# Attention block: probabilities divided before their transposition, values with heads on partitions, half-length tap waves, new instruction orders

**Profile.** The page is one execution under the profiler, slowest core; times in us unless marked ns, Lnnn a source line. Parts: engine busy times, 40 slices in busy tenths (PEclk is TensorE's granted clock), DMA queues, the critical chain, the costliest instruction groups (busy, mean ns, idle before and its releaser), DMA issues.

```text
span 253.1 us, 6610 instructions; the slowest of 8 cores (249.1 to 253.1 us)
## 1 busy us (share of the span) xinstructions
PE 228.4 (90%) x2266; PEld 181.7 (72%) x2266; DVE 155.3 (61%) x372; ACT 146.4 (58%) x330; POOL 172.8 (68%) x168
## 2 busy tenths in 40 slices
PE   8999989999899988999989999699899999898574
PEld 3399547767777767787868888487678688777564
DVE  1702827469485787948857882985479497652421
ACT  2021005117275758888787885879496868586220
POOL 1809386989969999956992994699369859960210
PEclk9977998599999999999999999999999999999955
DMA  4996300000121021003101120202001020040000
GB/s 116 233 262 169 126 10 3 0 1 5 30 51 42 12 55 29 0 13 76 26 10 45 27 50 14 53 3 51 4 3 31 19 63 1 13 108 0 15 19 21
DMA packets 13705, 11.42 MB, mean 45 GB/s; under 512 B 6845, under 2 KB 10858, under 8 KB 13674
## 3 DMA queue, kind: packets, MB, share of 16 engines
q1 hardware_dynamic: 13674, 11.00, 17.8%
HBM read 5.70 MB, written 0.52 MB: 25 GB/s over the span
## 4 chain that ended last, share of the span: by engine, by line
PE 57%; POOL 12%; issue 9%; ACT 7%; DVE 7%; DMA 4%; SPq 2%; POOLq 0%; DVEq 0%; ACTq 0%
PE p_qk L375 6%; PE p_qk L588 6%; PE p_v L375 5%; PE p_s L419 5%; POOL rn L1186 5%; PE p_small L616 4%; PE p_s L563 4%; PE p_t L375 4%; PE p_small L659 3%; ACT pS L751 3%; PE p_v L607 2%; POOL qk L1169 2%; PE p_t L579 2%; PE p_t L572 2%; PE p_t L538 2%
## 5 line engine op out<-in xcount | busy, mean ns | idle before, releaser
L1186 POOL TENSOR_TENSOR rn<-ss,minus_half 128x16 f32<-128x16 f32 x16 | 46.6, 2911 | 8.8 <-DVE ss L989 7.8
L751 ACT ACTIVATE pS<-p_s,nmax 128x128 f32<-128x128 f32 x128 | 35.8, 387 | 8.1 <-DVE nmax L993 7.7
L1169 POOL TENSOR_TENSOR qk<-t,rn 128x512 f32<-128x512 f32 x32 | 32.8, 1044 | 1.2 <-POOL rn L1186 1.0
L375 PE MATMUL p_qk<-wqkv,hT 128*128 128x512 f32 x96 | 29.0, 425 | 2.6 <-issue 2.1
L959 DVE TENSOR_TENSOR t<-p_qk,tab 128x512 f32<-128x512 f32 x32 | 21.9, 686 | 10.4 <-ACT sq L713 6.0
L1159 POOL TENSOR_TENSOR t<-t 128x512 f32<-128x512 f32 x16 | 20.5, 1280 | 8.0 <-DVE t L963 8.0
L993 DVE TENSOR_REDUCE nmax<-p_s 128x4 f32<-128x512 f32 x32 | 21.0, 685 | 7.0 <-PE p_s L563 6.9
L419 PE MATMUL p_s<-minus_half 128*16 128x256 f32 x96 | 24.1, 405 | 0.9 <-POOL minus_half L1090 0.9
L1164 POOL TENSOR_TENSOR t<-t 128x512 f32<-128x512 f32 x16 | 20.4, 1278 | 4.2 <-DVE t L963 4.1
L1190 POOL TENSOR_TENSOR mrs<-mrs,minus_half 128x2 f32<-128x2 f32 x8 | 5.6, 705 | 25.3 <-DVE mnm L1044 25.1
L375 PEld LDWEIGHTS p_qk<-wqkv,hT 128*128 128x128 f32 x96 | 17.1, 197 | 7.1 <-issue 4.2
(11 more groups left out here) (116 smaller groups left out, 524.3 us busy)
## 6 DMA issues: line engine op xcount, KB each, us to landing
Vs<-V SPq DMA_DIRECT2D x28, 130.0 KB, 2.4
wqkv_in<-in_wqkv_dram SPq DMA_DIRECT2D x2, 768.0 KB, 7.9
w_in<-in_w_dram SPq DMA_DIRECT2D x2, 341.0 KB, 8.6
x<-in_x_dram SPq DMA_DIRECT2D x4, 128.0 KB, 11.4
wave<-in_wave_dram SPq DMA_DIRECT2D x1, 512.0 KB, 4.4
back<-in_back_dram SPq DMA_DIRECT2D x1, 512.0 KB, 5.7
tab<-in_rope_dram SPq DMA_DIRECT2D x1, 512.0 KB, 12.9
wo<-in_wo_dram SPq DMA_DIRECT2D x1, 512.0 KB, 10.8
```

The lines of the kernel that those rows point to most:

```text
L375: last = nc.tensor.matmul(out, weights(a), moving(b), start=(k == 0), stop=(k == 2))
L751: last = nc.scalar.activation(pS[:, m % 2, j, :], p_s[:, j * P:(j + 1) * P], ACT.Exp, bias=nmax[:, m % 2, j:j + 1])
L1169: return nc.gpsimd.tensor_tensor(qk[:, m % 2, cols].rearrange("p (h d) -> p h d", d=DH), t1[:, m % 2, cols].rearrange("p (h d) -> p h d", ...
L1186: nc.gpsimd.tensor_tensor(rn[:, m % 2, :], ss[:, m % 2, :], minus_half[:, :], ALU.pow).then_inc(rn_done, 1)
```

**Old kernel.**

| what | value |
|---|---|
| time, median of 3 runs | 254.31 us (253.98 to 256.41) |
| profiled execution, its own time | 254.85 us |
| its span, slowest core (core 0) | 253.1 us |
| spans of the 8 cores | 249.1 to 253.1 us |
| granted TensorE clock, mean of each core | 0.948 to 0.968 |
| TensorE busy (matmul) | 228.4 us, 90% |
| GpSimd busy | 172.8 us, 68% |
| VectorE busy | 155.3 us, 61% |
| ScalarE busy | 146.4 us, 58% |
| chain of waits | TensorE 57%, GpSimd 12%, issue 9%, ScalarE 7%, VectorE 7%, DMA 4% |

**Computes.**

```python
x = x + ssm(layernorm(x))              # long convolution over time, taps summed over 16 decaying states
x = x + ffn(layernorm(x))              # x: 16 sequences x 512 tokens x 128, f32

def ffn_layer(x):                      # two layers
    q, k, v = split(shift_token(x) @ wqkv)          # 8 heads of 64
    q, k = rotary_xpos(l2norm(q) * qs, l2norm(k) * ks)
    sim = einsum("bhwid,bhwjd->bhwij", q * 8, k)    # windows of 64 queries, 128 keys
    attn = softmax(where(mask, -big, sim))
    x = x + (attn @ v) @ wo
    h = layernorm(shift_token(x)) @ w1 + b1
    a, g = split(h)
    return x + (a * gelu(g)) @ w2 + b2
```

**Modification.** The exponentials stay in PSUM (p_s), and the activation also writes each row's sum. VectorE takes reciprocals and writes the divided probabilities to SBUF (`sce`, `sco`), which are then transposed. The products with the values swap operands: V is the stationary one, and the result comes out with a head pair's 128 channels on partitions, in p_v. `recip`, `norm` and `tout` are gone, as is the column of ones. The taps are built from waves of 64 with six doublings and eight shifts. The MLP bias product is split by layer. Idle products come in groups of two instead of four (20 `warmup` groups instead of 12), and 8 such groups (`warmend`) are new at the end. All five orders are new.

```diff
-DOUBLINGS = 7
-WARM = 4
+DOUBLINGS = 6
+SHIFT = WINDOW
+SHIFTS = LEN // SHIFT
+WARM = 2
...
 
+            def warmend(n):
+
+                if n == 0:
+                    need(pe, odd_scaled, TOTAL)
+                for k in range(WARM):
+                    nc.tensor.matmul(p_s[0:2 * HEADS, 512:512 + 2 * P], minus_half[:, :],
+                                     minus_half[:, 0:1].broadcast_to([P, 2 * P]), start=True, stop=True)
+
             def taps(s):
                 t_low_free()
                 pe.wait_ge(grown, DOUBLINGS + 1)
                 pe.wait_ge(spread_done, 1)
                 pe.wait_ge(ident_in, 16 * 2)
                 for g in range(GROUPS):
-                    nc.tensor.matmul(p_t[:, g * TAPS * CHANNELS:(g + 1) * TAPS * CHANNELS], waves[:, g, :],
-                                     spread[:, g, :, :].rearrange("p a c -> p (a c)"), start=(g == 0), stop=True, skip_group_check=True)
+                    for h in range(2):
+                        nc.tensor.matmul(p_t[h * SHIFT:(h + 1) * SHIFT, g * TAPS * CHANNELS:(g + 1) * TAPS * CHANNELS], waves[:, g, :],
+                                         spread[:, g, h, :, :].rearrange("p a c -> p (a c)"), start=(g == 0), stop=True,
+                                         skip_group_check=True)
                 own = p_t[:, 0:512].rearrange("p (g a c) -> p a g c", g=GROUPS, a=TAPS)[:, 0]
                 nc.tensor.matmul(own, ident[0:1, :], omega[0:1, :].rearrange("p (g c) -> p g c", g=GROUPS),
...
             def score(m):
                 b = m % BLKS
-                need(pe, even_exp, m)
-                need(pe, odd_exp, m)
...
-            def values(m, a):
+            def val(m):
                 b = m % BLKS
+                v_free()
+                need(pe, even_copied, m + 1)
+                need(pe, odd_copied, m + 1)
                 need(pe, vs_in[b], 16 * (2 if b else 1) * (m // BLKS + 1))
-                for j in range(PAIRS):
+                for p in range(PAIRS):
                     for v, vals in ((0, Vs), (1, V)):
-                        at = a * 512 + j * VW
-                        last = nc.tensor.matmul(p_qk[v * DH:(v + 1) * DH, at:at + VW],
-                                                pT[:, m % 2, a * PAIRS + j, v * WINDOW:(v + 1) * WINDOW],
-                                                vals[:, b, 2 * j + a, :], start=True, stop=True)
-                return last
-
-            def vale(m):
-                need(pe, even_copied, m + 1)
-                q_free()
-                values(m, 0).then_inc(even_pv, 1)
-
-            def valo(m):
-                need(pe, odd_copied, m + 1)
-                k_free()
-                values(m, 1).then_inc(odd_pv, 1)
-
-            def tout(m):
-                need(pe, o_done, m + 1)
-                v_free()
-                for p in range(PAIRS):
-                    last = nc.tensor.transpose(p_v[:, p * P:(p + 1) * P], O[:, m % 2, p * P:(p + 1) * P], ident[:, :])
-                last.then_inc(ot_mm, 1)
+                        at = p * P + v * WINDOW
+                        for a in range(2):
+                            last = nc.tensor.matmul(p_v[a * DH:(a + 1) * DH, at:at + WINDOW], vals[:, b, 2 * p + a, :],
+                                                    pT[:, m % 2, a * PAIRS + p, v * WINDOW:(v + 1) * WINDOW], start=True, stop=True)
+                last.then_inc(pv_mm, 1)
 
             def wout(m):
...
             def exponent(m, a):
                 for j in range(a * PAIRS, (a + 1) * PAIRS):
-                    last = nc.scalar.activation(pS[:, m % 2, j, :], p_s[:, j * P:(j + 1) * P], ACT.Exp, bias=nmax[:, m % 2, j:j + 1])
+                    block = p_s[:, j * P:(j + 1) * P]
+                    last = nc.scalar.activation(block, block, ACT.Exp, bias=nmax[:, m % 2, j:j + 1],
+                                                accum_out=den[:, m % 2, j:j + 1])
                 return last
 
             def expe(m):
                 need(act, even_max, m + 1)
-                need(act, even_mm, m - 1)
+                need(act, even_rden, m - 1)
                 exponent(m, 0).then_inc(even_exp, 1)
 
             def expo(m):
                 need(act, odd_max, m + 1)
-                need(act, odd_mm, m - 1)
+                need(act, odd_rden, m - 1)
...
-                need(dve, power_done, DOUBLINGS + 1)
                 need(dve, par_done, 1)
-                nc.vector.tensor_tensor(coef[:, 1, :], coef[:, 0, :], powers[:, DOUBLINGS, :], ALU.mult).then_inc(coef_done, 1)
-                need(dve, power_done, DOUBLINGS + 2)
-                need(dve, coef_done, 1)
-                nc.vector.tensor_tensor(coef[:, 2:4, :], coef[:, 0:2, :],
-                                        powers[:, DOUBLINGS + 1, :].unsqueeze(1).broadcast_to([P, 2, GROUPS]), ALU.mult).then_inc(coef_done, 1)
-                need(dve, coef_done, 2)
+                for k in range(3):
+                    size = 1 << k
+                    need(dve, power_done, DOUBLINGS + 1 + k)
+                    need(dve, coef_done, k)
+                    nc.vector.tensor_tensor(coef[:, size:2 * size, :], coef[:, 0:size, :],
+                                            powers[:, DOUBLINGS + k, :].unsqueeze(1).broadcast_to([P, size, GROUPS]),
+                                            ALU.mult).then_inc(coef_done, 1)
+                need(dve, coef_done, 3)
                 dve.wait_ge(par_in, 16 * 2)
-                nc.vector.tensor_tensor(spread[:, :, :, :],
-                                        coef[:, :, :].rearrange("p a g -> p g a").unsqueeze(3).broadcast_to([P, GROUPS, TAPS, CHANNELS]),
-                                        choose[:, :].unsqueeze(1).unsqueeze(1).broadcast_to([P, GROUPS, TAPS, CHANNELS]),
-                                        ALU.mult).then_inc(spread_done, 1)
+                for h in range(2):
+                    last = nc.vector.tensor_tensor(spread[:, :, h, :, :],
+                                                   coef[:, h::2, :].rearrange("p a g -> p g a").unsqueeze(3).broadcast_to([P, GROUPS, TAPS, CHANNELS]),
+                                                   choose[:, :].unsqueeze(1).unsqueeze(1).broadcast_to([P, GROUPS, TAPS, CHANNELS]), ALU.mult)
+                last.then_inc(spread_done, 1)
 
             def own(s):
...
                 maxima(m, 1).then_inc(odd_max, 1)
 
-            def values_out():
-                return p_qk[:, :].rearrange("p (a c) -> p a c", a=2)[:, :, 0:4 * VW].rearrange("p a (h d) -> p a h d", d=VW)
-
-            def recip(m):
-                need(dve, even_pv, m + 1)
-                need(dve, odd_pv, m + 1)
-                need(dve, o_done, m)
-                nc.vector.reciprocal(rden[:, :, :], values_out()[:, :, :, DH]).then_inc(rden_done, 1)
-
-            def norm(m):
+            def scale(m, a):
+                heads = slice(a * PAIRS, (a + 1) * PAIRS)
+                exp_done, rden_done, read = ((even_exp, even_rden, even_mm), (odd_exp, odd_rden, odd_mm))[a]
+                need(dve, exp_done, m + 1)
+                nc.vector.reciprocal(rden[:, m % 2, heads], den[:, m % 2, heads]).then_inc(rden_done, 1)
                 need(dve, rden_done, m + 1)
-                need(dve, ot_mm, m - 1)
-                nc.vector.tensor_tensor(O[:, m % 2, :].rearrange("p (h a d) -> p a h d", a=2, h=PAIRS), values_out()[:, :, :, 0:DH],
-                                        rden[:, :, :].unsqueeze(3).broadcast_to([P, 2, PAIRS, DH]), ALU.mult).then_inc(o_done, 1)
+                need(dve, read, m - 1)
+                return nc.vector.tensor_tensor(pS[:, m % 2, heads, :], p_s[:, a * 512:(a + 1) * 512].rearrange("p (h j) -> p h j", h=PAIRS),
+                                               rden[:, m % 2, heads].unsqueeze(2).broadcast_to([P, PAIRS, P]), ALU.mult)
+
+            def sce(m):
+                scale(m, 0).then_inc(even_scaled, 1)
+
+            def sco(m):
+                scale(m, 1).then_inc(odd_scaled, 1)
 
```

The start of TensorE's order before and after, and its end from `score15`:

```diff
-warmup0 warmup1 warmup2 warmup3 warmup4 taps0 fwda0 tspec0 tspec1 warmup5 backa0 warmup6 fwdb0 warmup7 tin0 warmup8
+taps0 warmup0 warmup1 warmup2 tspec0 fwda0 tspec1 warmup3 warmup4 backa0 warmup5 fwdb0 warmup6 warmup7 warmup8 fwda1
...
-score15 tpe14 valo14 vale14 mt6 tpo15 tout14 tpe15 valo15 vale15 wout14 tout15 wout15 upa6 upb6 upc6 down6
-mt7 upa7 upb7 upc7 down7
+score15 tpo14 mt6 val14 wout14 tpo15 upa6 warmend0 tpe15 val15 wout15 warmend1 upb6 upc6
+warmend2 warmend3 down6 warmend4 warmend5 warmend6 mt7 warmend7 upa7 upb7 upc7 down7
```

More of the change, by code:

```diff
@@ L184, in build_program @@
         carry = tapsT[:, :, :].rearrange("p a d -> p (a d)")
-        products = waves[:, :, :].rearrange("p g t -> p (g t)").rearrange("p (i n) -> p i n", i=4)
+        product = sb("product", [P, 2, 2 * SPAN])
+        carried_products = spread[:, :, :, :, :].rearrange("p g h a c -> p (g h a c)").rearrange("p (i n) -> p i n", i=2)
+        products = [product[:, 0], product[:, 1], carried_products[:, 0], carried_products[:, 1]]
```

(79 more changed lines are left out.)

120 lines of the change are left out of this document (59 added, 61 removed).

**Forecast.** From about 60 to 230 us TensorE was taken to bound the kernel, busy 27.11 of 30 us. Savings of 6 + 2 + 1 = 9 us from 254.3 gave 245.3 us, range 240 to 251.5.

**Effect.** Run time went up by 7.1%.

The changed kernel took 276.47 us (median of 4 runs, 270.96 to 279.75) against 255.36 us before (4 runs): a ratio of 1.071 (95% interval 1.058 to 1.085). It is slower, where 245.3 us was forecast. The medians hold every run; the ratio is taken from runs in which both dies ran nearly alike, and since the cores of one run differ here by the cause itself, the experiments are read core by core.

The account below looks back on a forecast made before the run.

Parts of the forecast that it names:

- 6 us from the output transposes taken off TensorE: Stretch from about 60 to 230 us: removing 64 output transposes, 9.9 us of TensorE, was to keep 6 us.
- 2 us from idle products at the end: End: idle products in the gap hold the clock; 3.7 us saved at full speed, counted 2 for delayed MLP transposes.
- 1 us from an earlier start: Start: taps go ahead of the idle products and need one doubling less, but run on a colder engine: 1 us.
- its account of the clock: End, TensorE at clock 0.52: idle products should hold the clock for most of it; start: taps on a colder engine.
- colder engine: Start: taps placed first run on a colder TensorE, a price already counted in the 1 us gain.
- VectorE's 14.3 us: Reciprocals and scalings, 32 of each for 16 before: 14.3 us more on VectorE, about 0.9 us a block step.
- 21 of 30 us: VectorE's load in a 30 us window of the TensorE-bound stretch after some 2.7 us more, still below TensorE.
- strongest rival: Sums cost 0.2 us each, 26 us on ScalarE, which sets the pace: 261 us; slower by over 1% had chance 0.08.

**Why the prediction was wrong.**

The forecast was 245.3 us, by 6 us from the output transposes taken off TensorE, 2 us from idle products at the end and 1 us from an earlier start. Measured were 276.47 us, slower by a ratio of 1.071. The main cause is in none of its terms.

**The main cause, not in the sum: the granted clock of TensorE falls to 0.81 on pairs of cores (0 and 1, 2 and 3, and so on), for 159 us in the trace.** Every run of the changed kernel that lists its cores had two to eight of them with a mean clock below 0.90, and the slowest core is the time. On one program (the changed kernel with its idle products taken on zeros) a run without the fall took 261.63 us and the runs with it 273.57 to 275.46 us, so it is worth 12 to 14 us; with the changed kernel's normalisation left out it is worth 16 (253.41 us, and 269.37 to 269.85). In three of its six runs the changed kernel had cores with a mean clock of only 0.822 to 0.843, up to 282.1 us long, where cores at full clock took at most 259.4: there it cost more, with no trace kept. That the start brings it is shown on the kernel before, without anything of the new attention: 12 more idle products in its first 50 us gave 268.1 us and the fall in 5 of 5 runs, the same 12 in the middle 257.92 us and no fall in 4, and merely moving three groups of idle products from ahead of the taps to behind them gave 274.8 us and the fall in 7 of 7. Left as it was, that kernel had such cores in 1 of 36 runs. The traces of the changed kernel and of its variants point to the start too: where a core fell, it fell before its first score product (at 43 us, the score at 63.7 us, in the changed kernel itself), so before anything of the new attention had run. The step of the prediction that failed is its account of the clock: it took a clock held up as pure gain and a "colder engine" in the start as the only price, and had no term for a fall.

What in the start sets it off isn't settled. It isn't the idle products alone: with the start's idle products left out of the changed kernel a pair still fell in 3 of 4 runs, and with 20 of them ahead of the taps and none behind, pairs fell in 8 of 8. Nor is it that the convolution's spectra run at full clock, which in the kernel before ran in part at 0.50: in the profiled runs without the normalisation and with the idle products on zeros they ran at full clock on all eight cores and none fell, and in the kernel before with 12 idle products more the fall came though they had begun at half clock. What differs between the run that falls and the one that doesn't, on the same program, is not known.

A rule of the Trainium skill bears on this, in TensorE: Matmul & The Clock Gate, section Seeing it yourself: once a third core of a die runs dense matmuls, a peak-current limiter takes the whole die to 13/16 of the clock (0.8125) and holds it while the load lasts. The level agrees with the 0.81 here. Two things differ, and the measurement decides: pairs fell while the other pair of their die stayed at 1.00, and the clock came back after 159 us with TensorE still 24.82 of 28 us busy.

**The start was to gain 1 us.** The prediction saw 10.91 us of idle products ahead of the taps and put the taps first. They do start earlier, 10.58 instead of 12.39 us. But 40 idle products now lie between TensorE's steps of the start, instead of 20 ahead of the taps and 28 between, and the first row maxima, which mark the end of the start, come at 61.1 us on cores at full clock instead of 56.7. With these 40 left out they came at 53.7 us, and with 20 ahead of the taps and none behind at 53.1 us on the four cores that didn't fall: idle products ahead of the taps cost nothing there, those behind them 7 us. The colder engine was real: the taps took 3.63 us, and 2.06 us behind 20 idle products. With all cores near full clock a run without them took 255.4 us and one with them (on zeros) 261.63: 6 us. The step that failed is that only what stands ahead of the taps was counted, where what stands behind them is on the path.

**Of the 9.9 us of removed transposes 6 were to be kept.** None was: the steady stretch, from the first to the last row maxima, takes 167.7 us at full clock, 167.6 before. With the whole normalisation left out it takes 160.4 us, so 7.2 us come through when nothing takes the transposes' place. The row sums then cost 3.9 us (163.8 us with only them left out) and the scalings with their reciprocals 3.4. The direction was right; the two terms of this sum that were mis-sized are the row sums and what VectorE adds. A sum was estimated at 0.05 us of ScalarE. It is read by a separate instruction of 214 ns, and the reads also keep the exponentials from overlapping: 71.9 us of ScalarE for both, 34.7 us with the sums left out, 0.29 us a sum. And VectorE's 14.3 us were weighed only against its idle time (21 of 30 us), which held, 21.33 of 30; that reciprocal and scaling stand between the exponentials and their transposes got no price of its own. TensorE waited for the scalings on core 0 at full clock from 60 to 230 us, by line what for, total, times, longest:

```profile
PE p_t L582 <- DVE pS L1012: 3.9, 8, 0.7
PE p_t L589 <- DVE pS L1012: 3.8, 8, 1.0
```

The kernel before waited there for the exponentials, 2.8 us. The prediction's strongest rival, that a sum costs 0.2 us, 26 us in all, and ScalarE sets the pace, had the size of the read right (27.4 us in all) and its effect wrong: ScalarE, busy 22.60 to 25.37 us in each window of 30 from 60 to 180 us, had room left, and the sums cost 3.9 us.

**The end was to gain 2 us.** The clock stayed at 1.00 as foreseen, but from the last row maxima the end takes 28.5 us, 26.4 before. Without the idle products there it takes 27.8 to 28.5 us, without the normalisation 28.4. So neither is what made it longer; that leaves the rest of the change, the new order of its steps above all, which no run isolates.

Summed up, on cores at full clock: start 4.4 us longer, steady stretch the same, end 2 us longer. The fall of the clock comes on top, 11 us in the profiled execution and more in the worst runs.

**What to carry to other kernels.**

Look at the granted clock of every core, not at the mean, and count on a third level between half and full that, once reached, can hold for most of a kernel of this length: a change that makes TensorE's start denser can cost more there than it saves. Look at several runs, too, since one and the same program took 253.41 us and 269.85. Idle products that keep the clock up aren't free; each group has to be tried in its place, since three of them moved by one step made 20 us here (255.19 to 274.8 us), by the fall and by a later start. And what is taken off the busiest engine is worth its time only as far as no new step enters the chain that feeds it: the row sums and the scalings, 3.9 and 3.4 us, ate the 7.2 that were won.

**What the runs showed of the hardware.**

- The granted clock has a level of 0.81. It came on both cores of a pair, lasted 159 us in every trace (from 21, 25, 33, 43 or 51 us on), and ended with TensorE still loaded. In runs without a trace some cores had a mean clock of 0.822 to 0.843, which 159 us at 0.81 don't explain. At this level a score product took 302 ns (median) instead of 269.
- An activation of 128 columns with a row sum is two instructions, 349 and 214 ns. Without the sum it takes 352 ns, and 379 to 387 ns with its output in SBUF instead of PSUM. The read between two of them also ends their overlap: 128 take 44.1 us of ScalarE with it, 34.7 without.
- The granted clock of the first microseconds is written as 1.00 although products can run at half the rate: the first 12 records of idle products after the taps took 5.23 us on core 0 (436 ns each), 12 later ones 2.71 us (226 ns each).
